# Six edge tiles instead of four gathered by DMA, the second gather added to the first in place

### What is the reference?

```python
m_in = jnp.concatenate([h[row], h[col]], axis=1)
m = jax.nn.relu(m_in @ msg_W1 + msg_b1) @ msg_W2 + msg_b2
ew = jax.nn.sigmoid(jax.nn.relu(edge_attr @ edge_W1 + edge_b1) @ edge_W2 + edge_b2)
m = m * ew
agg = jax.ops.segment_sum(m, col, num_segments=n)
agg = jax.nn.relu(agg @ agg_W1 + agg_b1) @ agg_W2 + agg_b2
h = h + agg
h = h @ out_W + out_b
```

### Which lines change?

Six tiles (10 to 15) come by DMA and ten by TensorE, in another order. The second gather is issued with an add into the tile of the first, and VectorE's add goes. Six tiles of SBUF hold the rows; the copy of the second product to DRAM is issued before the last two of the six first gathers, and all second gathers wait for all first ones. The last two second gathers wait for the first two of them. The q and k loads move from before msg_W2 to before agg_W1, behind a wait for gathers 0, 1, 4 and 5.

```diff
         def gather_pair(t):
-
-            return (TP, HP, SB)[t % 3] if t < BY_PE - 2 else (SB, HP)[t - BY_PE + 2]
+            return (TP, HP, SB)[t % 3]
...
-        BY_DMA = [12, 13, 14, 15]
+        BY_DMA = [10, 11, 12, 13, 14, 15]
         BY_PE = ET - len(BY_DMA)
-        EDGES = [0, 1, 2, 3, 4, 5, 6, 12, 7, 13, 8, 9, 14, 10, 15, 11]
+        EDGES = [0, 1, 2, 3, 4, 5, 6, 10, 7, 11, 8, 12, 13, 9, 14, 15]
...
-        first_rows = [Hs[:, 0, :], Hs[:, 1, :], elT[:, 1, :], elT[:, 2, :]]
-        second_rows = [lay[:, 0, :], lay[:, 1, :], xT[:, :], tmp[:, 2, :]]
+        end_rows = [Hs[:, 0, :], Hs[:, 1, :], elT[:, 1, :], elT[:, 2, :], lay[:, 0, :], lay[:, 1, :]]
...
                 if n == L1D["agg_W1", 0]:

-                    sp.wait_ge(ev("rows1"), 64)
-                if n == L1D["msg_W2", 0]:
+                    sp.wait_ge(ev("rows0"), 64)

                     sp.dma_start(qk[:, :, 0:H3], tiles(io["L3_gnn_q1"])).then_inc(ev("ld_qk"), 16)
                     sp.dma_start(qk[:, :, H3:2 * H3], tiles(io["L3_gnn_k1"])).then_inc(ev("ld_qk"), 16)
...
-            def rows_sum(t):
-
-                i = BY_DMA.index(t)
-                dve.wait_ge(ev(f"rows{i // 2}"), 64)
-                step(dve.tensor_tensor(first_rows[i], first_rows[i], second_rows[i], ALU.add))
-
             def rows_relu(s):

                 t = EDGES[s]
+                i = BY_DMA.index(t)
+
+                dve.wait_ge(ev(f"rows{i // 2 % 2}"), 32 * (i // 4 + 1))
                 dve.wait_ge(ev("r_lo"), s - 1)
-                dve.tensor_scalar(tmp[:, s % 2, :], first_rows[BY_DMA.index(t)], ew[:, t:t + 1], 0.0, ALU.mult, ALU.max)\
+                dve.tensor_scalar(tmp[:, s % 2, :], end_rows[i], ew[:, t:t + 1], 0.0, ALU.mult, ALU.max)\
                    .then_inc(ev("rows_relu"), 1)

             for s in range(ET):
-                if s + 3 < ET and EDGES[s + 3] in BY_DMA:
-                    rows_sum(EDGES[s + 3])
...
             def rows(i, j):

                 t = BY_DMA[i]
-                pool.indirect_dma_start(second_rows[i] if j else first_rows[i], None, ends_dram[j],
-                                        bass.IndirectOffsetOnAxis(ap=idx[:, 1 - j, t:t + 1], axis=0)).then_inc(ev(f"rows{i // 2}"), 16)
+                return pool.indirect_dma_start(end_rows[i], None, ends_dram[j],
+                                               bass.IndirectOffsetOnAxis(ap=idx[:, 1 - j, t:t + 1], axis=0),
+                                               compute_op=ALU.add if j else ALU.bypass)
...
             for i in range(len(BY_DMA)):
-                rows(i, 0)
-            pool.wait_ge(ev("q_sum"), 2)
-            pool.dma_start(ends_dram[1], tmp[:, 2, :]).then_inc(ev("ends"), 16)
-            pool.wait_ge(ev("ends"), 32)
+                if i == 4:
+                    pool.wait_ge(ev("q_sum"), 2)
+                    pool.dma_start(ends_dram[1], tmp[:, 2, :]).then_inc(ev("ends"), 16)
+                rows(i, 0).then_inc(ev("ends"), 16)
+
+            pool.wait_ge(ev("ends"), 16 * (len(BY_DMA) + 2))
             for i in range(len(BY_DMA)):
-                if i == len(BY_DMA) - 1:
-
-                    pool.wait_ge(ev("pq_hi"), 3)
-                    pool.wait_ge(ev("pq_lo"), 3)
-                rows(i, 1)
+                if i == 4:
+
+                    pool.wait_ge(ev("rows0"), 32)
+                rows(i, 1).then_inc(ev(f"rows{i // 2 % 2}"), 16)
```

### Where does the old version spend its time?

How to read it: one execution, slowest core, us unless ns; L and a number is a source line. 1 busy time by engine, 2 the same in 40 slices (tenths; PEclk the granted TensorE clock), 3 DMA queues, 4 the chain that set the end, 5 groups by cost and what they waited for, 6 DMA issues and landing times.

```text
span 430.4 us, 5995 instructions
## 1 busy us (share of the span) xinstructions
PE 409.6 (95%) x2200; PEld 338.6 (79%) x2200; DVE 296.2 (69%) x590; ACT 201.1 (47%) x310; POOL 18.2 (4%) x29
## 2 busy tenths in 40 slices
PE   6999997999999999999997999999999999999993
PEld 3576876789888866887897899996456989999962
DVE  5865596798899678876575843152688867757765
ACT  2154466577576424554375752101124647545421
POOL 4000000000000000000242000000000000000000
PEclk9999999899999999999998989999999999999998
DMA  8999999999998607999257984484999948600001
GB/s 292 370 400 402 399 400 401 386 401 400 402 401 300 222 2 282 372 401 369 83 164 224 405 317 148 146 291 179 276 351 343 371 181 286 227 2 2 0 2 37
DMA packets 42421, 114.46 MB, mean 266 GB/s; under 512 B 4516, under 2 KB 5137, under 8 KB 42136
## 3 DMA queue, kind: packets, MB, share of 16 engines
q1 hardware_dynamic: 41160, 110.12, 68.9%
q0 software_dynamic: 800, 3.93, 2.9%
q10 hardware_dynamic: 432, 0.02, 0.1%
HBM read 112.89 MB, written 1.18 MB: 265 GB/s over the span
## 4 chain that ended last, share of the span: by engine, by line
PE 47%; issue 34%; DMA 6%; DVE 5%; SPq 2%; ACT 2%; POOL 2%; POOLq 0%; DVEq 0%; ACTq 0%
PE AC L544 7%; PE AC L528 7%; PE HP L528 6%; PE HP L544 5%; DMA raw<-L_gnn_W_dram 4%; PE SB L571 3%; PE TP L639 3%; PE HP L520 2%; PE AC L923 2%; PE HP L953 2%; PE TP L953 2%; PE SB L971 2%; DMA lay<-second_ends,idx 1%; SPq L406 1%; PE TP L735 1%
## 5 line engine op out<-in xcount | busy, mean ns | idle before, releaser
L1617 DVE TENSOR_TENSOR parts<-raw,parts 128x1152 fp32r<-128x1152 f32 (+1 forms) x70 | 89.3, 1310 | 18.0 <-ACT parts L1178 17.1
L1178 ACT ACTIVATE parts<-raw 128x1152 fp32r<-128x1152 f32 (+1 forms) x70 | 76.6, 1124 | 19.1 <-DMA raw<-L_gnn_W_dram 12.4
L544 PE MATMUL HP<-parts 128*128 128x384 f32 x306 | 58.1, 344 | 1.0 <-DVE parts L1617 0.7
L544 PEld LDWEIGHTS HP<-parts 128*128 128x128 f32 x306 | 52.8, 188 | 3.6 <-DVE parts L1617 1.4
L528 PE MATMUL AC<-raw,elT 128*128 128x384 f32 x128 | 44.8, 500 | 0.0
L544 PE MATMUL AC<-parts 128*128 128x384 f32 x228 | 43.1, 341 | 0.9 <-DVE parts L1685 0.6
L528 PE MATMUL HP<-raw,xT 128*128 128x384 f32 (+1 forms) x108 | 41.8, 534 | 0.3 <-ACT xT L1167 0.3
L544 PEld LDWEIGHTS AC<-parts 128*128 128x128 f32 x228 | 39.2, 188 | 2.5 <-DVE parts L1685 0.9
L528 PEld LDWEIGHTS AC<-raw,elT 128*128 128x128 f32 x128 | 24.2, 197 | 15.1 <-issue 2.0
L528 PEld LDWEIGHTS HP<-raw,xT 128*128 128x128 f32 x108 | 19.7, 190 | 16.2 <-issue 9.1
L1645 DVE CUSTOM_DVE_ANT_0 tmp<-Hs,G 128x768 f32<-128x768 f32 (+1 forms) x24 | 20.8, 868 | 14.1 <-ACT Hs L1216 8.2
(11 more groups left out here) (296 smaller groups left out, 660.5 us busy)
## 6 DMA issues: line engine op xcount, KB each, us to landing
raw<-L_gnn_W_dram SPq DMA_DIRECT2D x42, 1152.0 KB, 14.6
raw<-L_gnn_W_type_dram SPq DMA_DIRECT2D x12, 1152.0 KB, 9.5
raw<-L_gnn_W_dram SPq DMA_DIRECT2D x16, 768.0 KB, 5.9
raw<-L_gnn_msg_W_dram SPq DMA_DIRECT2D x6, 1152.0 KB, 16.8
raw<-L_gnn_agg_W_dram SPq DMA_DIRECT2D x4, 1152.0 KB, 10.6
G<-L_gnn_a_src_dram SPq DMA_DIRECT2D x10, 384.0 KB, 13.5
G<-L_gnn_a_dst_dram SPq DMA_DIRECT2D x10, 384.0 KB, 13.1
raw<-L_gnn_W_dram SPq DMA_DIRECT2D x6, 384.0 KB, 6.1
```

Of the source, the lines that this page charges most:

```text
L544: return pe.matmul(o, x[:, kt * P:(kt + 1) * P], w[:, j, :], start=start and first, stop=stop and final)
L1178: act.activation(hi_of(k), half_of(k), ACT.Copy).then_inc(ev("hi_made"), 1)
L1617: dve.tensor_tensor(lo_of(k), half_of(k), hi_of(k).bitcast(F32), ALU.subtract).then_inc(ev("lo_made"), 1)
```

### How long did it take before?

| what | value |
|---|---|
| time, median of 3 runs | 428.65 us |
| the profiled execution's own time | 432.22 us |
| its span | 430.4 us |
| busy: PE, PEld, DVE, ACT, POOL | 95%, 79%, 69%, 47%, 4% |
| edge loop on PE, first gather to last scatter | 215.9 to 252.7 us |
| one tile gathered by PE (eight matmuls) | 1.55 us |
| one tile scattered by PE (four matmuls) | 0.85 us |
| longest idle of PE in the loop, before the scatter at 232.04 | 2.89 us |
| granted clock of PE, 232 to 234 us and 236 to 252 us | 0.50 and 1.00 |
| DMA, 236 to 252 us | about 400 GB/s |
| SyncE's wait for the last gather | 32.3 us |

### Faster or slower?

Run time went up by 2.2%.

The changed kernel takes 437.08 us, the median of 4 runs (435.12 to 439.53), against 428.43 us before: a ratio of 1.0216, 95% interval 1.0173 to 1.0258. It is 8.65 us slower. The forecast was 433.0 us.

The account below looks back on a forecast made before the run. The prediction took the weights, starting 9 us later, and the out_W split to hold back the agg_W1 product: 428.65 us before, plus 3 for its later start and 1.4 for the clock, gives 433.0 us, range 428.0 to 437.5.

Parts of the forecast that it names:

- Direction and path: Edge loop and agg_W1 product: later weights turn the loop's gain into waiting; slower at a chance of 0.68.
- slack: Before the change, out_W lands about 252 to 254 and its split starts at 255.44: hardly 2 us to spare.
- the agg_W1 product 3 us late: After out_W's second half lands near 263, three activations and a copy start this product near 267, 3 us later.
- the cost of the add in place: Second gathers ahead of the weights' release: adding in place costs 1 us for each of two rounds in series.
- the two more tiles in two rounds: Gathers ahead of the weights' release: gathers 4 and 5 land near 238.0 against a release at 232.58, 5.4 us later.
- the small q and k loads: SyncE's loads, now ahead of the weights: they delay the weights' start by 1.5 us, an estimate without a row.
- The clock: TensorE before the agg_W1 product: idling some 6 us lowers its clock, which adds 1.4 us.
- The loop: TensorE's edge loop: two gathers fewer at 1.55 us each save 3.1 us, a gain that turns into waiting.

### Why was the prediction right in direction and too small?

The main cause of the measured outcome is the late release of the weights: SyncE holds the loads of agg_W1, agg_W2 and out_W back until gathered rows have landed. With the change they are issued 11.1 us later, counted from the first copy of rows to DRAM (34.35 for 23.21 us). ScalarE must split out_W, which lands last, before it makes the copies that the agg_W1 product needs, and TensorE waits for them. When that split alone was put behind those copies, with the weights just as late, ten executions took 429.34 to 435.77 us, median 431.6, where eight of the changed kernel took 434.99 to 439.53; the ratio to the kernel before fell from 1.0216 and 1.0167, in two measurements, to 1.0067. So some 4 to 6 us of the loss went with this wait. The split had not held the kernel before: ScalarE stood idle for 2.40 us behind it. The rest, 2 to 3 us, went when the second gather of each tile, which adds into the rows of the first, was made a plain copy too (ratio 0.9985); in one profile of each the edge loop then ended 3.0 us earlier (42.64 for 45.63 us after the first copy), which points to slow gathers lengthening the loop too, though the loop of the changed kernel differed by as much between its two profiles.

- **Direction and path.** The forecast said that the weights have hardly 2 us of slack, that two rounds of slower gathers use it up, and that the loop's gain turns into waiting for out_W. The traces show the wait, though the slack was larger, by the 2.40 us in which ScalarE stood idle behind the split. The forecast put the agg_W1 product 3 us late; it came 5.4 and 5.6 us late in two profiles.
- **The step that failed is the cost of the add in place,** a term of the sum that was too small. It was put at 1 us for each of two rounds, as an estimate without a row. With the second gathers made plain copies, which leaves the first product out of six tiles, the weights were released 4.6 us earlier, against these 2 us, and the time fell to 432.0 us. The rest of the delay, 6.6 us, is close to the 6.9 us that the forecast had for it (5.4 for the two more tiles in two rounds, 1.5 for the small q and k loads). An adding gather landed after 6.3 to 7.2 us, a plain one after 4.5 to 4.7, and the same 2.36 MB took 14.2 us of the sixteen DMA engines instead of 7.7 us, in 866 packets instead of 481. By the Trainium skill, page "DMA: Bandwidth & Descriptors", section "Rules for kernel authors", an accumulating DMA reads its destination and writes it later; the packets and the engines' time that the add brings here agree with more work for each row, while the profile doesn't say which packets are those reads.
- **The clock** is the second term that was too small in one of two profiles. The forecast added 1.4 us, without a working, for TensorE's clock after an idle of some 6 us. In the second profile of the change an idle of 5.11 us was followed by a granted clock of 0.50 from 267 to 270 us and 0.56 from 270 to 274 us, and the agg_W1 product took 11.16 us instead of 8.44: 2.7 us, nearly twice the term. After an idle of 1.64 us, in the first profile, the product took 8.28 us, no longer than before; after one of 3.2 to 3.4 us, in three variants of the kernel, 9.90 us. The Trainium skill, page "TensorE: Matmul & The Clock Gate", section "Part 1: The HAM clock gate", has two levels, 1.2 and 2.4 GHz; the shares of 0.50 and 1.00 agree, and 0.56 is a stretch with a part of each (0.50 up to 273 us, 0.73 from there to 274).
- **The loop.** The forecast held that two gathers less on TensorE save 3.1 us, lost again in the wait. The edge loop itself did not get shorter: it ended after 46.8 and 43.8 us in two profiles, 43.1 us before. In the second, TensorE waited 6.6 us for ScalarE and VectorE in it, against 3.5 us. With plain gathers and the split moved, the kernel was level with before (429.7 us, ratio 0.9985, interval 0.9942 to 1.0028), so no gain of 3 us lay behind the losses in that form either.
- **The small q and k loads,** moved ahead of the weights, were put at 1.5 us. They take 1.0 us from the release to the first weight load. With them back in their old place the kernel took 435.8 us; that is inside the spread of the changed kernel, so their share of the time is not settled.

The loop of one and the same kernel ended 3.0 us apart in two executions, and the windows show where. In the one with the longer loop the scatter after the long wait for the gathers came 0.5 us later; then the granted clock was low for longer (0.74, 0.50 and 0.62 in three windows from 231 to 240 us, against 0.76, 0.67 and 1.00), and the scatters from there on were 1.5 to 1.7 us behind. At the end of the loop, after waits of 1.32 and 0.66 us in both, the clock fell a second time; in that execution this caught the last twelve matmuls ahead of the last scatter (2.93 us instead of 1.60). The kernel before had 1.00 from 236 to 251 us. Why the low stretches began and ended where they did stays open. A kernel that releases the weights earlier with the adding gathers was not tried.

### What carries over to other kernels?

Before moving work from an engine to DMA, ask what is queued behind those transfers: here a wait ahead of the bulk loads made their landing, not the engine's work, set the next stage. An engine that splits or converts weights in program order should do so behind whatever feeds the critical product, unless the weights are sure to have landed; here that order alone took the kernel from 437.1 to 431.6 us. And an add inside a DMA should be priced by DMA time per row, not as an instruction that disappears: in the kernel before, with its four tiles, adding in place alone shortened the loop by 2.7 us in its profile and lost it to the weights, at 429.1 us beside 429.5 us.

### What did the hardware show that was not expected?

- An indirect gather of 128 rows of 3 KB that adds to its destination took nearly twice the DMA time of one that copies (14.2 against 7.7 us of all sixteen engines for six). GpSimd's issue of one grew as well, from between 0.95 and 1.60 us to between 1.54 and 2.10 us.
- The same product took 8.28, 9.90 and 11.16 us after idle times of 1.64, 3.2 to 3.4 and 5.11 us. A wait of 3.2 us or more cost TensorE more than its length here.
